# Moving four of the next graph's eight value tiles behind transposes of the third layer's nodes

### Which function is being tuned?

```
x = _L0_gnn_ref(x, adj, ...)   # feat_proj = x @ fc_w.T + fc_b; masked leaky logits, softmax; atten @ feat_proj + x
x = _L1_gnn_ref(x, adj, ...)   # single-head attention, layer norm
x = _L2_gnn_ref(x, adj, ...)   # q, k, v; 8 heads, logits + log(adj); softmax; @ Wo.T + bo; layer norm(x + out)
x = _L3_gnn_ref(x, adj, ...)   # layer norm g1, b1; q, k, v; 8 heads with adjacency; @ Wo + bo; layer norm; gelu MLP
```

### Which lines change?

Value tiles 0 to 3 stay behind the output product. Tiles 4 and 5 are computed behind the first pair of `y3_t` transposes, tiles 6 and 7 behind the second pair. ScalarE empties 0 to 3 after the first two normalized pairs as before; 4 and 5 it empties before the first bias of layer 3's queries, 6 and 7 after it has emptied its part of the second pair of transposes. The code ahead of the first graph follows the new order of the banks.

```diff
-    ("x_t", range(4), "A"), ("key0", range(2), "A"), ("o2", range(4), "D"), ("proj0", range(8), "A"),
-    ("y3_t", range(2), "AD"), ("q3.0", range(1), "D"), ("k3.0", range(1), "D"),
-    ("y3_t", range(2, 4), "AD"), ("q3.0", range(1, 2), "D"), ("k3.0", range(1, 2), "D"),
+    ("x_t", range(4), "A"), ("key0", range(2), "A"), ("o2", range(4), "D"), ("proj0", range(4), "A"),
+    ("y3_t", range(2), "AD"), ("proj0", range(4, 6), "A"), ("q3.0", range(1), "D"), ("k3.0", range(1), "D"),
+    ("y3_t", range(2, 4), "AD"), ("proj0", range(6, 8), "A"), ("q3.0", range(1, 2), "D"), ("k3.0", range(1, 2), "D"),
...
-            def next_values(b):
+            def next_values(b, tiles):
 
-                for t in range(T):
+                for t in tiles:
...
                             for i in (2 * half, 2 * half + 1):
                                 turn("y" + n + "_t", i, group)
+                        if layer:
+                            next_values(b, range(4 + 2 * half, 6 + 2 * half))
                         for i in (2 * half, 2 * half + 1):
                             wait_emptied(pe, b, "y" + n + "_t", i)
...
                     if layer == 0:
-                        next_values(b)
+                        next_values(b, range(4))
...
                         if u == 2:
                             empty_turn(b, "y" + n + "_t", 1)
+                        if layer and u in (0, 2):
+                            next_values(b, range(4 + u, 6 + u))
                         name = "qk"[q_or_k] + n
                         wait_lin(act, b, f"{name}.{g}", half)
...
-                            if place < T // 2:
+                            if place < 2:
                                 next_values(b, range(2 * place, 2 * place + 2))
```

More of the change, by code:

```diff
@@ L871, in _ @@
             pe.sem_inc(lin_done, PLACE[("proj0", 0)] - PLACE[("key0", 1)] - 1)
-            next_values(0)
+            next_values(0, range(4))
+            wait_lin(pe, 0, "proj0", 3)
+            pe.sem_inc(lin_done, PLACE[("proj0", 4)] - PLACE[("proj0", 3)] - 1)
+            next_values(0, range(4, 6))
+            wait_lin(pe, 0, "proj0", 5)
+            pe.sem_inc(lin_done, PLACE[("proj0", 6)] - PLACE[("proj0", 5)] - 1)
+            next_values(0, range(6, 8))
             wait_lin(pe, 0, "proj0", T - 1)
@@ L1093, in _ @@
             next_keys(0)
-            next_values(0, range(T))
-            wait_emptied(act, 0, "proj0", T - 1)
-            act.sem_inc(act_emptied, N_ACT - emptied_before("proj0", T - 1)[0] - 1)
+            for i, n in ((0, 4), (4, 2), (6, 2)):
+                next_values(0, range(i, i + n))
+                wait_emptied(act, 0, "proj0", i + n - 1)
+                after = emptied_before("proj0", i + n)[0] if i + n < T else N_ACT
+                act.sem_inc(act_emptied, after - emptied_before("proj0", i + n - 1)[0] - 1)
             layer0_start(1)
```

### What did one profiled run look like?

The page is one execution under the profiler, slowest core; times in us unless marked ns, Lnnn a source line. Parts: engine busy times, 40 slices in busy tenths (PEclk is TensorE's granted clock), DMA queues, the critical chain, the costliest instruction groups (busy, mean ns, idle before and its releaser), DMA issues. The chain is left out here.

```text
span 4405.9 us, 69070 instructions
## 1 busy us (share of the span) xinstructions
PE 4008.1 (91%) x21040; PEld 2132.4 (48%) x21040; DVE 3064.9 (70%) x5088; ACT 2175.0 (49%) x3830; POOL 1921.0 (44%) x1064
## 2 busy tenths in 40 slices
PE   7998999989999889998899898998989989899898
PEld 5534365343753437533375334743347433474334
DVE  3797737977379764797647976479755787557884
ACT  3365533655336553365534655246543466435563
POOL 1174702756026550365503655036540466404562
PEclk9999999999999999999999999999999999999999
DMA  3201102011020110201102011120111201111010
GB/s 108 75 20 34 51 16 73 18 35 51 25 66 16 37 49 30 61 16 37 48 30 62 14 39 49 32 58 13 39 49 37 54 13 40 51 37 51 10 42 15
DMA packets 106283, 176.52 MB, mean 40 GB/s; under 512 B 27296, under 2 KB 50336, under 8 KB 105888
## 3 DMA queue, kind: packets, MB, share of 16 engines
q1 hardware_dynamic: 105888, 171.69, 13.6%
HBM read 83.12 MB, written 8.39 MB: 21 GB/s over the span
## 5 line engine op out<-in xcount | busy, mean ns | idle before, releaser
L1485 POOL TENSOR_TENSOR region_p<-region_p,mask 128x1024 f32<-128x1024 f32 x608 | 1448.2, 2397 | 387.6 <-ACT region_p L947 385.4
L1226 DVE TENSOR_REDUCE row_max_bf<-ps 128x1 bf16<-128x1024 f32 x832 | 1012.2, 1221 | 143.0 <-PE ps L703 129.9
L734 PE MATMUL ps<-region_p,shelf 128*64 128x512 f32 x3584 | 926.8, 596 | 0.1
L947 ACT ACTIVATE region_p<-ps 128x512 f32<-128x512 f32 x1216 | 664.8, 595 | 437.8 <-PE ps L675 437.6
L675 PE MATMUL ps<-region_q,region_k 97*64 97x512 bf16 x4096 | 665.4, 386 | 45.1 <-DVE region_p L1212 44.6
L703 PE MATMUL ps<-region_k,region_q 96*64 96x512 bf16 x3712 | 580.0, 383 | 14.5 <-DVE row_max_bf L1222 14.5
L1212 DVE TENSOR_TENSOR region_p<-ps,mask 128x512 f32<-128x512 f32 x832 | 529.9, 680 | 36.3 <-ACT ps L943 35.8
L1495 POOL TENSOR_TENSOR rstd<-var_eps,minus_half 128x2 f32<-128x2 f32 (+1 forms) x160 | 116.6, 729 | 982.6 <-DVE var_eps L1157 982.6
L943 ACT ACTIVATE ps<-ps 128x512 f32<-128x512 f32 x832 | 446.1, 581 | 139.8 <-PE ps L675 133.2
L675 PEld LDWEIGHTS ps<-region_q,region_k 97*64 97x64 bf16 x4096 | 223.0, 109 | 455.4 <-DVE region_p L1212 206.0
L703 PEld LDWEIGHTS ps<-region_k,region_q 96*64 96x64 bf16 x3712 | 202.1, 110 | 451.5 <-issue 406.1
(11 more groups left out here) (160 smaller groups left out, 5255.9 us busy)
## 6 DMA issues: line engine op xcount, KB each, us to landing
mask<-in_adj SPq DMA_DIRECT2D x64, 512.0 KB, 7.4
mask<-in_adj_t SPq DMA_DIRECT2D x64, 512.0 KB, 3.5
y_t<-o_raw SPq DMA_DIRECT2D x224, 64.0 KB, 2.0
sums_t<-o_raw SPq DMA_DIRECT2D x224, 64.0 KB, 2.0
region_q<-region_p SPq DMA_DIRECT2D x192, 64.0 KB, 2.0
region_k<-region_p SPq DMA_DIRECT2D x192, 64.0 KB, 2.0
region_q<-sums_t SPq DMA_DIRECT2D x192, 64.0 KB, 2.0
region_k<-sums_t SPq DMA_DIRECT2D x192, 64.0 KB, 2.0
```

The costliest lines, as they stand in the source:

```text
L734: last = nc.tensor.matmul(ps[64 * c:64 * c + 64, VALUE_BANK, :], values_and_one, probs[:, t % RING, c * HALF:(c + 1) * HALF], start=(t == ...
L947: nc.scalar.activation(probs[:, t % RING, c * HALF:(c + 1) * HALF], scores_t, ACT.Exp, scale=DK ** -0.5).then_inc(exp_done, 1)
L1226: nc.vector.tensor_reduce(row_max_bf[i][:, t:t + 1], flat[:, pair_of(h[1], t) * HALF:(pair_of(h[1], t) + 2) * HALF], AX.X, ALU.max)\
L1485: nc.gpsimd.tensor_tensor(p, p, mask[:, t, :], ALU.mult).then_inc(masked_pool, 1)
```

### What were the times without the change?

| what | before |
| --- | --- |
| median of 3 runs (lowest, highest) | 4409.37 us (4402.8, 4414.69) |
| span of the profiled execution | 4405.9 us |
| TensorE busy | 4008.1 us, 91% |
| VectorE busy | 3064.9 us, 70% |
| ScalarE busy | 2175.0 us, 49% |
| GpSimd busy | 1921.0 us, 44% |
| matmuls of the value tiles (two records for each f32 matmul), all graphs | 288 records, 379 ns in the median |
| TensorE idle before transposes of the normalized nodes, until ScalarE | 58.4 us in 16 waits |
| TensorE idle between those transposes and the first half's products, seventh graph | 2.15 us |
| granted clock, second half's products of the seventh graph, 3637.6 to 3639.6 us | 0.50 |
| granted clock, the same products of the eighth graph, 4181 to 4183 us | 1.00 |

### Faster or slower?

New time over old: 1.0034, so close to no change.

The kernel after the change takes 4424.6 us in the median of 6 runs (4422.6 to 4431.37); before, on the same chips, 4409.82 us (4402.8 to 4414.69). The ratio is 1.0034 with a 95% interval of 1.0023 to 1.0046: slower by 14.8 us, or 0.34%.

The account below looks back on a forecast made before the run. Where the change acts, the chain of VectorE's variances, GpSimd's power and ScalarE's normalization was the limit, not TensorE. Per graph +0.9 or -0.8 us, over seven +6 or -6, about nothing in the mean: 4410 us, 4397 to 4425.

Parts of the forecast that it names:

- the likeliest case: Whole kernel: a time within 0.3% of the kernel before, chance 0.64, against 0.16 for faster and 0.20 for slower.
- the four tiles taken out from behind the output product give nothing: Wait before layer 3's first transposes: no value copy holds the chain up, so it grows from 5.6 to about 9 us.
- the first half's products would run at the full clock and end earlier: First half's products of layer 3: tiles in the wait let the clock rise earlier, ending them about 1 us sooner.
- this is lost behind ScalarE and VectorE: Chain to the second half's y_t: the 1 us gain is lost, as ScalarE's copies delay the bias VectorE works from.
- the copies make y_t late by about 0.9 us in seven graphs of eight: ScalarE before its first bias: four operations, 0.94 us, delay y_t about 0.9 us; in the last graph about nothing.
- about 2.6 us of wait would remain before the second half's products: TensorE before the second half's products: with y_t later, about 2.6 us idle remain despite two tiles placed there.
- the slump of the clock behind it (a stretch at half speed) would be gone with an even chance: Second half's products, clock at 0.50: two tiles before them may keep it up, giving back some 1.7 us; even chance.
- The forecast's own terms: Wait before the second half's products: 2.79 us before, y_t 0.9 later, first products 1 sooner, tiles 1.8 a pair.
- the loss and gain of this place would be all, +6 or -6 us over the graphs: Layer 3's second half: per graph +0.9 us with the slump, -0.8 without; over seven graphs +6 or -6 us.
- the strongest way to the slower side: Whole kernel: every slump stays, 0.94 us counts in each graph, a later phase adds slow stretches in some: 4424 us.

### Why was the prediction right and wrong?

The kernel got slower by 14.8 us (4424.6 against 4409.82 us, ratio 1.0034, interval 1.0023 to 1.0046). The forecast was 4410 us, no change that counts, with a range of 4397 to 4425. The time fell inside at the very edge, 0.4 us from the end of the range, and the likeliest case was wrong: there was a change clear of the noise. That the range still held it owes something to luck, as the steps below show.

The main cause: ScalarE, which works in order, copies two value tiles (four small operations, 0.81 us) between its last normalization and its first bias of layer 3. The second half's y_t hangs on that bias through five back-to-back operations of VectorE, and TensorE waits for y_t. With nothing changed but that these copies follow the first two biases, the kernel took 4400.5 us, where the kernel before took 4412.5 us on the same chip: a ratio of 0.9979, in place of the change's 1.0034. The same four operations put into the kernel before, at the same place, made it slower too (ratio 1.0019, interval 1.001 to 1.0028). In the traces TensorE's products behind y_t start 0.54 us later in the mean of the eight graphs, some 4 us in all; the rest of the 14.8 us has to come from stretches at half speed, and that is shown only in part.

- That the four tiles taken out from behind the output product give nothing, since ScalarE's normalization sets the end of that wait: right. The wait grew from 5.58 to 9.08 us in the seventh graph, and there the transposes started at the same distance from the next input's transposes, 27.8 us.
- That the first half's products would run at the full clock and end earlier, and that this is lost behind ScalarE and VectorE: right for the change. Four w_q products took 1.88 us instead of 3.57, and y_t came no earlier for it. It is lost only behind the copies: with them moved behind the biases, the second half's products started 0.38 us earlier than before the change (40.69 against 41.07 us).
- That the copies make y_t late by about 0.9 us in seven graphs of eight: the mechanism was right, the size too large. The copies took 0.81 us, and the second half's products started 0.62 us later in the mean of the first seven graphs (41.54 against 40.92 us from the next input's transposes), in the last 0.02 us. Part of the copies filled time in which ScalarE had waited for TensorE's first product: from the start of its last normalization to that of the bias it was 1.20 us before, and 1.00 us where nothing stands between them and TensorE is ahead.
- That about 2.6 us of wait would remain before the second half's products, and that the slump of the clock behind it (a stretch at half speed) would be gone with an even chance: the wait was put somewhat too short, and the gain mostly failed to come. The forecast's own terms give more than 2.6: 2.79, longer by 0.9 and about 1, less 1.8, is 2.9. The wait was as long as before (2.85 against 2.79 us in the seventh graph), as the added tiles' time was eaten by the earlier start of the wait and the later y_t. The slump stayed in 6 graphs of 8, and was gone in the two whose wait was 1.78 us. It goes when the wait gets shorter: with the copies behind the biases it was 1.92 us and the slump was in 1 graph; with only the second pair moved it was 0.96 us and in none; with only the first pair moved it was 3.62 to 4.81 us and in all eight.
- That the loss and gain of this place would be all, +6 or -6 us over the graphs: this step failed most. In the profiled executions this place gave 2.6 of 17.7 us. Another 10.0 us arose between the first scores of layer 3 and the next graph, in code that was not touched, with the clock at half speed for 170.7 us there instead of 129.7 (34.30 us became 35.71 for the MLP's stretch of the third graph, up to its last ff1 product), and 4.7 us at the start, up to the first transposes of the second graph's input. The prediction named slow stretches further on only as the strongest way to the slower side, with 4424 us, and what happened comes near it in kind. That its figure fits to 0.6 us is luck: it had every slump stay and 0.94 us counted in each graph, and six slumps stayed and 0.54 us counted in the mean.

How much of the 14.8 us the delay brings in the untouched part isn't shown. With the four operations put into the kernel before, that part grew by 10.2 us in the profiled execution, but the two medians are only 7.6 us apart. The same part was also longer than before, by 4.4 and 6.4 us, in the two kernels that were faster (copies behind the biases; only the second pair moved). In single traces it was thus longer with every edit, and the traces don't tell apart what the delay adds and what any shift of the phase, or another execution, would.

The 4.7 us at the start belong for the most part to that one execution: the kernel with the copies behind the biases runs the same code there and took 331.8 us, not 335.8; the three others had between 330.6 and 332.4 us and the kernel before 331.1. The runs don't tell which of the later slumps a given delay brings.

Four such operations cost about 8 us in the old order of TensorE (4420.06 against 4412.5 us) and about 24 us in the new (a ratio of 1.0034 against 0.9979). In the old order the second half's products had the slump in seven graphs with and without them. In the new order it was in one graph without them ahead of the bias and in six with them: there was more to lose.

### What carries over to other kernels?

When work of one engine is moved into a gap, look up where its consumer, in order on another engine, has to take it: here 0.81 us of copies ahead of the operation on which the chain hangs cost more than the gap gave. Put the consumer's part behind that operation. Where a kernel idles TensorE for two to four microseconds at many places, as this one does, a shift of half a microsecond isn't priced by its own length: fill the last gap before dense work first (that move alone took the kernel to a ratio of 0.9971), and count the slumps in the trace before and after. And hold the difference of two traces against that of the medians before it is given to a cause: here 17.7 us stood against 14.8, and 14.4 against 7.6.

### What did the runs show of the hardware?

The granted clock of TensorE has the two levels 0.50 and 1.00 (1.2 and 2.4 GHz) in all six traces. The 24 dense matmuls of the second half stand behind a wait in each of the 48 graphs of the six traces. Of the 18 graphs in which this wait was 0.90 to 2.15 us, the clock was at 0.50 during part of these matmuls in one; of the 30 in which it was 2.49 to 4.81 us, in 28. The edge isn't sharp: the one graph had a wait of 2.01 us, and the two in which the clock stayed up had 2.59 us. What had not been expected is how much the same code differs from graph to graph: the part of a graph after the first scores took between 488.3 and 491.7 us before the change, with the clock at 0.50 for 13.7 to 23.9 us of it, and between 486.6 and 492.4 us with the copies behind the biases, with 17.1 to 27.3 us at 0.50.

The Trainium skill, "TensorE: Matmul & The Clock Gate", section "Part 1: The HAM clock gate", says that the gate's own beat runs freely and doesn't start over with the kernel, so that the point at which the clock turns depends on where the matmuls happen to fall. The traces agree with the last part: in the third graph's MLP the clock fell 2.72 us behind the start of the same transposes before the change and 2.13 us with it. And with only the delay added, the clock was at 0.50 for 23.9 us in place of 13.7 in the part of the first graph behind its first scores, whose code was the same, and this part took 491.6 us in place of 488.4. That the beat doesn't start over with the kernel, no run here shows.
